# Mixture-of-experts rows written straight to token order, with overlapping last tiles, an earlier last batch and shared inputs kept on chip

**Trace summary.** The page is one execution under the profiler, slowest core; times in us unless marked ns, Lnnn a source line. Parts: engine busy times, 40 slices in busy tenths (PEclk is TensorE's granted clock), DMA queues, the critical chain, the costliest instruction groups (busy, mean ns, idle before and its releaser), DMA issues.

```text
span 721.7 us, 15603 instructions
## 1 busy us (share of the span) xinstructions
PE 635.6 (88%) x4916; PEld 610.1 (85%) x4916; DVE 473.7 (66%) x1318; ACT 478.0 (66%) x1330; POOL 410.3 (57%) x454
## 2 busy tenths in 40 slices
PE   7977999999999999999899999998682699899773
PEld 6766999998998999999899999898682588788772
DVE  5463788888787787797797786775456244443345
ACT  2565989898797898788888888775251254454220
POOL 2046788786896896897798797761306000000573
PEclk8886999999999999999999999999696699999886
DMA  8690000000000000000000001032112333332354
GB/s 208 196 302 0 2 2 1 2 30 1 31 1 32 30 1 30 31 2 30 30 2 30 31 2 59 30 111 89 59 59 77 128 110 104 95 104 89 117 170 136
DMA packets 36151, 46.32 MB, mean 64 GB/s; under 512 B 5385, under 2 KB 31209, under 8 KB 36073
## 3 DMA queue, kind: packets, MB, share of 16 engines
q1 hardware_dynamic: 31784, 35.69, 15.8%
q0 software_dynamic: 3456, 9.44, 4.0%
q10 hardware_dynamic: 832, 0.21, 0.1%
HBM read 27.63 MB, written 17.69 MB: 63 GB/s over the span
## 4 chain that ended last, share of the span: by engine, by line
PE 54%; DVE 11%; issue 11%; POOL 7%; ACT 5%; DMA 3%; SPq 1%; DVEq 0%; ACTq 0%; POOLq 0%
PE ps_s L210 14%; PE ps_q L210 11%; PE ps_o L210 11%; PE ps_y L210 6%; PE ps_t L965 5%; POOL routed_in L1714 3%; PE ps_m L210 2%; DMA xg<-routed_in 2%; ACT probs L1218 2%; DVE pT_lo L283 2%; DVE nmax L1408 2%; DVE x L1563 2%; PE ps_o L989 1%; ACT qswap L1195 1%; POOL routed_in L1721 1%
## 5 line engine op out<-in xcount | busy, mean ns | idle before, releaser
L1218 ACT ACTIVATE probs<-ps_s,nmax 128x256 f32<-128x256 f32 x256 | 118.9, 475 | 16.2 <-DVE nmax L1408 15.9
L210 PE MATMUL ps_q<-xa,wq_hi 128*128 128x256 f32 x512 | 102.9, 299 | 11.5 <-DVE qf L1403 9.1
L1696 POOL TENSOR_TENSOR qswap<-qswap,qsin 128x512 f32<-128x512 f32 x64 | 82.5, 1289 | 52.1 <-ACT qswap L1195 51.5
L1408 DVE TENSOR_REDUCE nmax<-ps_s 128x2 f32<-128x512 f32 x128 | 86.8, 678 | 13.2 <-PE ps_s L210 12.5
L210 PEld LDWEIGHTS ps_q<-xa,wq_hi 128*128 128x128 f32 x512 | 82.0, 199 | 14.3 <-DVE qf L1403 11.6
L1195 ACT ACTIVATE pT_hi<-ps_t 128x512 fp32r<-128x512 f32 x128 | 76.6, 599 | 24.9 <-PE ps_t L965 23.3
L1699 POOL TENSOR_TENSOR qf<-qf,qswap 128x512 f32<-128x512 f32 x64 | 82.4, 1287 | 14.9 <-DVE qf L1403 10.6
L1703 POOL TENSOR_TENSOR q_lo<-qf,q_hi 128x512 fp32r<-128x512 f32 x64 | 84.9, 1327 | 2.0 <-ACT q_hi L1195 2.0
L210 PE MATMUL ps_s<-kT_hi,q_hi 128*128 128x256 f32 x256 | 79.0, 309 | 6.4 <-POOL q_lo L1703 5.2
L1195 ACT ACTIVATE qswap<-ps_q 32x512 f32<-32x512 f32 x128 | 75.5, 590 | 12.8 <-PE ps_q L210 10.6
L283 DVE TENSOR_TENSOR pT_lo<-ps_t,pT_hi 128x512 fp32r<-128x512 f32 x128 | 81.8, 677 | 0.0
(11 more groups left out here) (282 smaller groups left out, 1984.6 us busy)
## 6 DMA issues: line engine op xcount, KB each, us to landing
xg<-routed_in SPq DMA_DIRECT2D x39, 128.0 KB, 2.1
routed_out<-yb SPq DMA_DIRECT2D x39, 128.0 KB, 1.7
normal_turned<-xf SPq DMA_DIRECT2D x8, 512.0 KB, 2.6
xa<-normal_turned SPq DMA_DIRECT2D x8, 512.0 KB, 3.9
wq_raw<-Wq_dram SPq DMA_DIRECT2D x16, 192.0 KB, 5.2
x<-x_dram SPq DMA_DIRECT2D x8, 256.0 KB, 5.3
wout_raw<-Wout_dram SPq DMA_DIRECT2D x8, 256.0 KB, 6.1
out_dram<-x SPq DMA_DIRECT2D x8, 256.0 KB, 2.1
```

Source lines behind the costliest of these rows:

```text
L210: last = nc.tensor.matmul(out, stat, mov, start=start and n == 0, stop=stop and n == len(terms) - 1, skip_group_check=skip)
L1218: last = nc.scalar.activation(probs[h % 3][:, j, :], L.ps_s[h % 2][:, j, :], ACT.Exp, bias=nmax[:, h % NH, j:j + 1], accum_out=rsum[:, h % ...
L1408: vec.tensor_reduce(nmax[:, h % NH, :], L.ps_s[h % 2][:, :, :], AX.X, ALU.max, negate=True).then_inc(ev.max_done, 1)
L1696: gp.tensor_tensor(qs, qs, L.qsin[:, :].unsqueeze(1).to_broadcast([P, 2, S]), ALU.mult).then_inc(ev.qrot_part, 1)
```

**Timings so far.**

- time, median of 3 (lowest to highest): 724.48 us (718.76 to 739.23)
- profiled execution: time, span: 723.85 us, 721.7 us
- busy: TensorE matmul, VectorE, ScalarE, GpSimd: 88%, 66%, 66%, 57%
- mean granted clock of TensorE: 0.929

**Task.**

```python
scores = softmax(x @ gate_w)                       # 2048 tokens, 8 experts
topk_w, topk_idx = top_k(scores, 2)                # two experts for each token
g = silu(einsum('td,edh->teh', x, w_gate)) * einsum('td,edh->teh', x, w_up)      # h = 176
routed = einsum('teh,ehd,te->td', g, w_down, comb) # comb: the two weights, else 0
shared = silu(x @ sw_gate) * (x @ sw_up) @ sw_down # hidden width 352
out = x_residual + routed + shared
```

**Patch.**

- A scattered row is two values wider: its token's place in the output of its first choice, and the row number at which the first choice was put. From them VectorE works out, tile by tile (`rows_to`), where each result goes; GpSimd scatters each tile's result to token order with one indirect DMA (`rows_home`). The final gather is then one plain DMA per batch on SyncE's queue.
- The last tile of an expert starts so early that it ends with the expert's rows; rows that another tile has done, or that are not the expert's, go to spare rows. The clearing after the router is replaced by one transfer at the start (`clear`).
- The last batch has its own buffer for normed tokens, and its projection, norm, router work and table stand earlier in all queues; its scatter stands behind them on GpSimd. Four splits of expert weights move, three into the last pairs of attention and one further ahead.
- Shared inputs of batches 2 to 5 lie in the space of the attention's output weights, so all are loaded before the last stage; there, TensorE runs two units ahead of the down-projection, and VectorE finishes a batch between the two halves of a unit.
- Some small router instructions are merged, and the spread of the softmax's reciprocals is a reduce in place of a copy.

```diff
-ROWS = E * ROOM + E * P
+ROWS = E * ROOM + P
+WIDE = D + 2
+TOKENS = B * S
...
-        xs = nc.dram_tensor("routed_in", (ROWS, D), F32, kind="Internal").ap()
-        ys = nc.dram_tensor("routed_out", (TILES * P, D), F32, kind="Internal").ap()
+        xs = nc.dram_tensor("routed_in", (ROWS, WIDE), F32, kind="Internal").ap()
+        ys = nc.dram_tensor("routed_out", (TOP * TOKENS + TILES * P, D), F32, kind="Internal").ap()
         xfs = nc.dram_tensor("normal_turned", (B, P, 2 * KD * S), F32, kind="Internal").ap()
 
-        xhat_f = sb("xhat_f", [P, NT, D])
+
+        xhat_f, xhat_g = (sb(f"xhat_{x}", [P, NT, WIDE]) for x in "fg")
+        xhat_of = [xhat_f] * (B - 1) + [xhat_g]
...
+        halves = [t[:, n * NP // 2:(n + 1) * NP // 2, :].rearrange("p a b -> p (a b)").rearrange("p (n k s) -> p n k s", **by_parts)
+                  for t in (L.wo_hi, L.wo_lo) for n in range(2)]
+        shared_in = [L.xa[0][:, :, :, :], L.xa[1][:, :, :, :], *halves, L.xa[0][:, :, :, :], L.xa[1][:, :, :, :]]
...
+        def routed(i, r):
+            return r + 1 if i == B - 1 else r
+
+
+        part_round.update({PAIRS - 3 + n: PARTS + n for n in range(3)})
...
             def load_turned(b):
                 if b < 2:
                     sp.wait_ge(ev.q_full, PAIRS - NP * (1 - b))
+                elif b < 6:
+                    sp.wait_ge(ev.out_done, PAIRS)
                 else:
-                    sp.wait_ge(ev.gu_full, ES * (b - 1))
+                    sp.wait_ge(ev.gu_full, ES * (b - 5))
                 sp.wait_ge(ev.xf_stored, 16 * (b + 1))
-                sp.dma_start(L.xa[b % 2][:, :, :, :].rearrange("p n k s -> p (n k s)").bitcast(F32), xfs[b, :, :]).then_inc(ev.xfs_loaded[b % 2], 16)
+                sp.dma_start(shared_in[b].rearrange("p n k s -> p (n k s)").bitcast(F32), xfs[b, :, :]).then_inc(ev.in_loaded[b], 16)
...
             def load_rows(j):
                 if j >= 4:
                     sp.wait_ge(ev.xt_full, j - 3)
+                    sp.wait_ge(ev.to_done, j - 3)
                 row = nc.sync.value_load(row0_i[0:1, j:j + 1], min_val=0, max_val=ROWS - P)
                 sp.dma_start(xg[j % 4][:, :], xs[bass.ds(row, P), :]).then_inc(ev.xg_loaded[j % 4], 16)
-
-            def store_rows(j):
-                sp.wait_ge(ev.y_done, j + 1)
-                sp.dma_start(ys[tile(j), :], yb[j % 3][:, :]).then_inc(ev.y_stored[j % 3], 16)
...
+            def clear():
+                sp.wait_ge(ev.zeros_set, 3)
+                sp.dma_start(xs[:, :].rearrange("(e n) m -> n e m", n=P)[:, 0:E * ROOM // P + 1:ROOM // P, :],
+                             xhat_g[:, 0:1, :].to_broadcast([P, E + 1, WIDE])).then_inc(ev.cleared, 16)
+
+            def gather(b):
+                sp.dma_start(got[b][:, :, :, :].rearrange("p k j m -> p (k j) m"),
+                             ys[b * TOP * S:(b + 1) * TOP * S, :].rearrange("(n p) m -> p n m", p=P)).then_inc(ev.gathered[b], 16)
+
+            clear()
...
-                    clear_spare()
-                    load_turned(2)
-                    load_turned(3)
+                    for b in range(2, FIRST):
+                        load_turned(b)
             sp.wait_ge(ev.table_done, 2)
             sp.wait_ge(ev.scattered, 64 * B)
-            sp.wait_ge(ev.cleared, 16 * E)
-            sp.wait_ge(ev.spare_cleared, 16)
-            for j in range(4):
+            for j in range(TILES):
                 load_rows(j)
-            load_turned(4)
-            load_turned(5)
-            load_rows(4)
-            for j in range(TILES):
-                if j + 5 < TILES:
-                    load_rows(j + 5)
-                store_rows(j)
-            for b in range(6, B):
-                load_turned(b)
+                if j >= 4 and FIRST <= j < B:
+                    load_turned(j)
+            for n in range(3):
+                sp.wait_ge(ev.y_stored[n], 16 * len(range(n, TILES, 3)))
+            for b in range(B):
+                gather(b)
             for b in range(B):
...
             attend(HEADS - 1)
+            project(PAIRS - 2)
             gate_up(0, 1)
-            project(PAIRS - 2)
-            down(0, 0)
+            project(PAIRS - 1)
             rank(B - 2)
             gate_up(0, 2)
-            project(PAIRS - 1)
+            down(0, 0)
+            gate_up(1, 0)
             down(0, 1)
-            gate_up(1, 0)
+            turn_f(B - 1)
+            gate_up(1, 1)
             down(0, 2)
-            gate_up(1, 1)
+            logits(B - 1)
+            gate_up(1, 2)
             down(1, 0)
-            gate_up(1, 2)
+            gate_up(2, 0)
             down(1, 1)
-            turn_f(B - 1)
-            gate_up(2, 0)
+            rank(B - 1)
+            gate_up(2, 1)
             down(1, 2)
-            logits(B - 1)
-            gate_up(2, 1)
+            gate_up(2, 2)
             down(2, 0)
-            gate_up(2, 2)
+            gate_up(3, 0)
             down(2, 1)
-            gate_up(3, 0)
+            gate_up(3, 1)
             down(2, 2)
-            gate_up(3, 1)
-            rank(B - 1)
+            gate_up(3, 2)
             down(3, 0)
-            gate_up(3, 2)
             down(3, 1)
             down(3, 2)
             pe.wait_ge(ev.table_done, 1)
...
-            for b in range(FIRST, B):
-                if b == FIRST:
-                    gate_up(b, 0)
-                    pe.wait_ge(ev.y_done, TILES)
-                gate_up(b, 1)
-                down(b, 0)
-                gate_up(b, 2)
-                down(b, 1)
-                if b + 1 < B:
-                    gate_up(b + 1, 0)
-                down(b, 2)
+            last = ES * B - 1
+            for n in range(ES * FIRST, ES * B + 2):
+                if n <= last:
+                    if n == ES * FIRST + 1:
+                        pe.wait_ge(ev.y_done, TILES)
+                    gate_up(*divmod(n, ES))
+                if n >= ES * FIRST + 2:
+                    down(*divmod(n - 2, ES))
...
             def normal_f(b):
                 act.wait_ge(ev.rsf_done, b + 1)
-                if b >= 1:
+                if b == B - 1:
+                    act.wait_ge(ev.cleared, 16)
+                elif b >= 1:
                     act.wait_ge(ev.scattered, 64 * b)
                     act.wait_ge(ev.xf_turned, b)
                 for j in range(NT):
-                    last = nc.scalar.activation(xhat_f[:, j, :], L.x2[:, b, j, :], ACT.Identity, scale=rstd_f[:, j:j + 1], bias=off_f[:, j:j + 1])
+                    last = nc.scalar.activation(xhat_of[b][:, j, 0:D], L.x2[:, b, j, :], ACT.Identity, scale=rstd_f[:, j:j + 1], bias=off_f[:, j:j + 1])
...
-                vec.tensor_copy(rinv[g % 2][:, :, :, :], rinv_1[g % 2][:, :, :].unsqueeze(3).to_broadcast([P, NT, 2, RANK])).then_inc(ev.rinv_done, 1)
+                vec.tensor_reduce(rinv[g % 2][:, :, :, :].rearrange("p j n c -> p (j n) c"),
+                                  rinv_1[g % 2][:, :, :].rearrange("p j n -> p (j n)").unsqueeze(2).unsqueeze(3).to_broadcast([P, 2 * NT, RANK, 1]),
+                                  AX.X, ALU.max).then_inc(ev.rinv_done, 1)
...
+                vec.tensor_copy(xhat_of[b][:, :, D + 1], row_f[:, 0, :]).then_inc(ev.tags_done, 1)
+
+            def tokens(b):
+                if b == B - 1:
+                    dve.wait_ge(ev.cleared, 16)
+                elif b >= 1:
+                    dve.wait_ge(ev.scattered, 64 * b)
+                vec.tensor_scalar(xhat_of[b][:, :, D], L.token[:, :], float(b * TOP * S), None, ALU.add).then_inc(ev.tags_done, 1)
...
-            def ways_back():
-
-                step(vec.tensor_tensor(shift[:, :], last_tile[:, :], n_tiles[:, :], ALU.subtract))
...
+                step(vec.scalar_tensor_tensor(row_of[:, :], expert_f[:, :], float(ROOM), low[:, :], ALU.mult, ALU.add))
+                vec.tensor_copy(row0_i[:, :], row_of[0:1, :]).then_inc(ev.table_done, 1)
...
+            def rows_to(j):
+
+                dve.wait_ge(ev.xg_loaded[j % 4], 16 * (j // 4 + 1))
+                x = xg[j % 4]
+                step(vec.scalar_tensor_tensor(is_second[j % 2][:, :], x[:, D + 1:D + 2], row_of[:, j:j + 1], L.second[:, :], ALU.not_equal, ALU.mult))
+                vec.scalar_tensor_tensor(to[:, j:j + 1], is_second[j % 2][:, :], x[:, D:D + 1], left_out[:, j:j + 1], ALU.add, ALU.max
+                                         ).then_inc(ev.to_done, 1)
...
+            finished = {ES * FIRST + 3 + n: b for n, b in enumerate((*range(B - 2), B - 1, B - 2))}
+
+            def finish(b, k):
+                if k == 0:
+                    if b < B - 1:
+                        dve.wait_ge(ev.acc_done, b + 1)
+                    dve.wait_ge(ev.gathered[b], 16)
+                for j in range(NT):
+                    last = vec.scalar_tensor_tensor(L.x2[:, b, j, :], got[b][:, k, j, :], L.weight[:, b, j, k:k + 1], L.x2[:, b, j, :],
+                                                    ALU.mult, ALU.add)
+                if k == 0 or b == B - 1:
```

(131 more changed lines are left out.)

127 lines of the change are left out of this document (54 added, 73 removed).

**Forecast.** The prediction took TensorE to bound the kernel except at the join and the end: 724.5 - 20 (join) - 3 (tiles) - 19 (end) = 682 us, 8 in 10 between 664 and 701.

**After the run.** Change in run time: -7.1%.

The changed kernel took 679.45 us (median of 4, 665.83 to 690.62) beside 721.62 us for the kernel before (median of 4, 716.92 to 739.23). The ratio is 0.929, 95% interval 0.917 to 0.941. The profiled execution took 672.81 us, with a span of 671.0 us (before: 723.85 and 721.7 us). One thing is needed to read the times: the stretch ahead of the first softmax exponential took between 62 and 82 us in the profiles, 66.5 us in the one of the changed kernel shown here and 81.3 us in another of it, with TensorE's granted clock between 20 and 60 us at 0.88 and at 0.50 (the lower of its two levels), so the ratio is of the shorter executions of each kernel alone, and stages are compared by their own lengths.

A forecast was written before the change was run, and what follows sets the result against it.

The forecast's parts named there:

- 20 us off the join: Join between attention and tiles: tiles begin near 546 us instead of 565.70, 20 us less in all.
- 3 off the tiles: The 39 tiles: loads no longer stand behind stores in one queue, 3 us less.
- 19 off the end: End after the tiles: 12 units at about 2.7 us with additions between them, about 32 us, 19 us less.
- the two large terms: The forecast savings at the join, 20 us, and at the end after the tiles, 19 us.
- A small term: The forecast saving in the tiles, 3 us.
- 32 gathers of 0.95 us on GpSimd paced this stage: End: the gathers set the pace until VectorE's last additions end at 719.2 us, 51 us after the tiles.
- 9 had been counted: Join: the last pair's low part, made behind the scatter of batch 6, held the last batch; new order saves 9 us.
- its 9 us: Join: the clearing held the tiles from 549.56 to 561.3 us; with only the scatter left to land, 9 us go.
- the landing of the scatter as the new end of the join: Join: after the change only the scatter has to land, 2.4 us after its last issue, before the tiles.
- a stretch that TensorE bounds: Tiles: TensorE, busy for 94 of 102 us, bounds the 39 tiles at 2.6 us each.
- The rival in which indirect stores take 12 us to land and pace the tiles: Tiles: three buffers pace them at 4 us each, adding some 55 us, about 740 us; slower in all: 0.03.

**Why the prediction was right, and where its terms were off.**

The prediction was 682 us, from 20 us off the join, 3 off the tiles and 19 off the end. It came out right (679.45 us, ratio 0.929), and the direction and the sizes of the two large terms held, though not all of their reasons. That 682 lies so near to 679.45 is partly luck: the profiled execution took 672.81 us and gained more than the 42 us of the sum, 50.7 us. A small term was five times too small, and a cost was left out.

The main causes of the 50.7 us, each with its number:

- **The end, 19.5 us (forecast 19).** It fell from 55.3 to 35.8 us because gathers and order changed together. The step "32 gathers of 0.95 us on GpSimd paced this stage" did not hold: plain gathers with the old order of TensorE and VectorE still gave 53.0 us, and in the kernel before VectorE waited for a gather only once, 1.45 us. The order paced it: TensorE and VectorE took turns, and TensorE, idle three times for 2.4 to 3.9 us, then worked at half its clock for 13.6 us in all. The gathers, issued until 710.80 us, were close behind. With the new order alone (indirect gathers kept) the stage took 60.2 us. The term came out right because the change removes both. What is left is VectorE's work, 98% busy in the middle of the stage.
- **The join, 19.2 us (forecast 20), counted from the last exponential.** The low part of the last pair came at 508.90, 0.07 us after its high part, and no longer waited behind a scatter; that order alone, made in the kernel before (where the last batch has no buffer of its own), took 5.7 us off, where 9 had been counted. The clearing is gone, but its 9 us are not simply won: with the rows made ready 12 us later the tiles of the changed kernel began only 3.9 us later. The forecast had the landing of the scatter as the new end of the join, with the 12 units of the shared expert fitting in ahead of it; in fact these units end it, and the table on VectorE left TensorE dry for 5.01 us. Putting the table three units later brought the tiles forward by 3.7 us. How the 19.2 us divide between the order, the earlier router work and the missing clearing was not separated.
- **The tiles, 16.1 us (forecast 3).** This term was mis-sized. The step that failed took the tiles for a stretch that TensorE bounds, because it was busy for 94 of 102 us, and left 3 us for loads no longer standing behind stores. SyncE issued each load behind the store of the tile six before it, which waits for that tile's result, and that loop was the pace: with only the stores moved to GpSimd's queue the tiles of the kernel before took 85.3 instead of 100.6 us, and with only the old wait put into the changed kernel they took 99.4 instead of 84.5. The matmuls' ends are modelled, so a share of 92% did not prove a bound; the loads on the chain at 600.26, 613.05 and 625.82 us, five tiles apart, were the sign in the profile of before.
- **Attention, 4.4 us longer (not forecast).** Splits of expert weights moved into its last pairs cost 2.5 to 5 us, and TensorE waited 11.3 instead of 5.2 us for the queries' low part, which stands behind the scatters on GpSimd in both kernels; what doubled that wait stays open. The spread as a reduce gave back about 8 us: with a copy in its place attention took 438.7 us instead of 430.4.

The rival in which indirect stores take 12 us to land and pace the tiles did not come about: they took 0.96 us each on GpSimd, landed 2.4 to 5.2 us after issue (median 2.5) in a second profile of the changed kernel, and TensorE stayed busy for 89.2 of 90 us.

**What to carry to other kernels.**

Look in each DMA queue for a load that stands behind a store waiting for a result: here the chain showed it as a load every five or six tiles, although TensorE looked 92% busy. Where two bounds of the same length stand side by side, as the gathers and the order of the end stage did, removing either alone can give almost nothing (53.0 and 60.2 us against 55.3) and both together much (35.8). Once a wait is taken away, look for what ends the stage next, and move work that doesn't hurry, like the table, behind what feeds the engine that ends it.

**What the runs showed of the hardware.**

A plain float32 copy on VectorE was not a cheap instruction beside GpSimd: the copy of 128x256 took 0.28 to 0.29 us in the seven cases with no GpSimd arithmetic beside it in the trace with the copy put back, and 0.28 to 1.42 us in the 57 others, while the reduce that does the same took 0.41 to 0.42 us in all 64. The longest copy, with the GpSimd instruction beside it (start us, us, instruction):

```profile
64.69 1.29 POOL L1745 TENSOR_TENSOR q_lo<-qf,q_hi 128x512 fp32r<-128x512 f32 x1
...
64.71 1.42 DVE L1434 COPY rinv<-rinv 128x256 f32<-128x256 f32 x1
```

Of the 55 copies that began while GpSimd was at such an instruction, 54 ended 0.15 to 0.16 us after that instruction did. The Trainium skill, SBUF — State Buffer, section "SBUF: two separate sides", says that the two engines share a pair of ports as "an exclusive lock, not a bandwidth split", which some of VectorE's modes take. This trace agrees: the copy that meets GpSimd's work ends just behind it and takes up to five times as long, and the reduce never does.

Sending four scatters of 128 rows in a row, about 1.27 us apart, was costly on an engine that was not full: GpSimd was busy for only 57 to 61% of the span, yet putting 24 of them in halves behind the queries' work went with 13 us less of attention (428.4 to 415.2 us), of which the clock can have given some 3.5.
